# WKV weights of an RWKV block from one difference per step, in a patch-embedding tower on one Trainium2 core

## The chip, the core and the metric

The kernel runs on one core of a Trainium2 chip. The metric is device time in microseconds of one launch. Engines are named as in the profile: PE (TensorE, matrix products), DVE (VectorE), ACT (ScalarE), POOL (GpSimd), SP (SyncE, here only DMA).

## What is computed

16 images of 96x96 pixels become 36 tokens each of width 256; after a layernorm comes one RWKV block (time mixing, channel mixing), then a quantised gated feed-forward. The change touches the WKV recurrence of the time mixing only. For each channel, with a decay w (negative) and a bonus u, it goes over the tokens t of an image:

```
ww  = u + kt;            qq  = max(pp, ww)
e1  = exp(pp - qq);      e2  = exp(ww - qq)
y   = (e1 * aa + e2 * vt) / (e1 * bb + e2)
ww2 = pp + w;            qq2 = max(ww2, kt)
e1b = exp(ww2 - qq2);    e2b = exp(kt - qq2)
aa, bb, pp = e1b * aa + e2b * vt,  e1b * bb + e2b,  qq2
x   = x + (sigmoid(xr @ Wr.T) * y) @ Wo.T
```

Behind it stand a second layernorm, a time shift, two mixes, and the channel mixing: `x + sigmoid(xr @ Wrec.T) * (relu(xk @ Wkey.T)^2 @ Wval.T)`.

## The kernel before, in words

Channels lie on the 128 partitions, in two blocks (FB = 2). The 576 tokens are cut in two halves of 8 images (CH = 2), so that a tile of one half has 128 x 576 elements: two channel blocks of 288 tokens. The tiles of the recurrence are padded by one column per image (37 for 36), so that one scan instruction goes through all images and channel blocks of a half; the pad column starts an image anew. `now(t, c)` is a tile without the pad, `before(t, c)` the same shifted by one token.

Each engine has its list of calls in the order written in its block, and goes through it strictly in this order; semaphores (`wait_ge`, `then_inc`) link the engines. No planner is at work. The PE list has warm-up products between (`warm_wkv`, `warm_mix`), which write a bank that nobody reads; `warm_wkv` waits in between for `weight_ready` and `den_ready`.

The recurrence of half c in before, DVE unless said otherwise:

- `maxima(c)` (L718): a scan that gives pp for every token.
- `exponents(c)`: two instructions (L725, one per channel block) for ww2 - qq2 into `ex[0]`, and one over both blocks (L727) for kt - qq2 into `ex[1]`.
- `bonus_exponents(c)`: two instructions (L733) for ww - pp into `gain`.
- ACT: `exps01(c)` (L442), one Exp over both `ex` tiles (1152 elements); `gain_out(c)` (L446), one Exp over `gain` (576).
- `weight_state(c)` (L743), a scan for bb, needs `exps01`; `denominator(c)` (L754) needs the gain and bb; `arrival(c)` (L739) e2b * v; `value_state(c)` (L748), a scan for aa; `joint(c)` (L769) needs the denominator and ACT's `soft_exp(0, c)` (L429); then `logsig`, `numerator`, and `rwkv(c)` (L786), which gives PE's `wkv_out(c)` its operand.
- PE's products go to `residual(c)` (L792). The second layernorm is: squares on ACT (L363, L365), their sum on PE (L1182), `rstd(1, c)` on ACT (L373 Ln, L382 Exp), `normalise(1, c)` on DVE (L696), `affine(1, c)` on ACT (L390, one instruction per channel block), `shift(1, c)` on DVE (L706), `mix(1, c, 0)` and `mix(1, c, 1)` on DVE (L712). The first mix is the operand of PE's `receptance(c)`, the second of `keys(c, ...)` (both L1077).

Layernorm 1 of the other half, its mixes and the preparation of the feed-forward weights (`block_maxima(i)`, L613, a reduction of 128 x 1536 elements, `round_weights`, `rescale` and others) are put between these calls on DVE. On ACT the order around the recurrence is, for half 0: `rstd(0,1)`, `exps01(0)`, `affine(0,1)`, `value_out(0)` (L400), `gain_out(0)`, `soft_abs(0,0)` (L421), `soft_exp(0,0)` (L429), `joint_log(0)`; for half 1: `rstd(1,0)`, `affine(1,0)`, `exps01(1)`, `soft_abs(0,1)`, `value_out(1)`, `gain_out(1)`.

Of the kernel before, what the change touches and what calls it, by code (L numbers as in the profile page):

```python
# [14 lines left out]
P = 128  # L15
D = 256
FB = D // P
# [37 lines left out]
def build(nc, patches_d, vecs_d, wtok_d, wk_d, wv_d, wr_d, wo_d, wrec_d, wkey_d, wval_d, wgate_d, wup_d,  # L55
# [3 lines left out]
    ALU = mybir.AluOpType  # L59
# [4 lines left out]
    with ctx:  # L64
        def sb(name, *shape, dtype=fp32):
            return ctx.enter_context(nc.sbuf_tensor(name, list(shape), dtype))

        def sem(name):
            return ctx.enter_context(nc.semaphore(name))
# [24 lines left out]
        eps1 = sb("eps1", P, 1)  # L94
        eps2 = sb("eps2", P, 1)
        wneg = sb("wneg", P, FB)
        floor = sb("floor", P, FB)
        wo_sum = sb("wo_sum", P, FB)
        wo_mean = sb("wo_mean", P, FB, P)
# [22 lines left out]
        kp = padded(0)  # L122
# [28 lines left out]
        def rows(t):  # L151
# [47 lines left out]
        kp_ready, v_ready, abs_ready, ea_ready, soft_ready, logsig_ready, sig_r_ready = (  # L199
            sem(n) for n in ("kp_ready", "v_ready", "abs_ready", "ea_ready", "soft_ready", "logsig_ready",  # L200
                             "sig_r_ready"))
        pp_ready, first_ready, arg0_ready, arg1_ready, diff_ready, exp01_ready, gain_ready = (
            sem(n) for n in ("pp_ready", "first_ready", "arg0_ready", "arg1_ready", "diff_ready", "exp01_ready",
                             "gain_ready"))
        ev_ready, weight_ready, value_ready, den_ready, bonus_ready, num_ready = (
            sem(n) for n in ("ev_ready", "weight_ready", "value_ready", "den_ready", "bonus_ready", "num_ready"))
        rneg_ready, joint_ready, lnden_ready, rw_ready = (
# [32 lines left out]
        def now(t, c, b=None):  # L240
            return t[:, c, :, 1:TP] if b is None else t[:, c, b * CI:(b + 1) * CI, 1:TP]

        def before(t, c, b=None):
            return t[:, c, :, 0:TOK] if b is None else t[:, c, b * CI:(b + 1) * CI, 0:TOK]
# [101 lines left out]
        def _(act):  # L346
# [90 lines left out]
                act.activation(cols(ea, c), cols(ea, c), ACT.Exp).then_inc(sig_r_ready, 1)  # L437

            def exps01(c):
                act.wait_ge(arg0_ready, FB * (c + 1))  # L440
                act.wait_ge(arg1_ready, c + 1)
                act.activation(now(ex01, c), now(ex01, c), ACT.Exp).then_inc(exp01_ready, 1)  # L442

            def gain_out(c):
                act.wait_ge(diff_ready, FB * (c + 1))
                act.activation(now(gain, c), now(gain, c), ACT.Exp).then_inc(gain_ready, 1)  # L446

            def joint_log(c):
                act.wait_ge(joint_ready, c + 1)
# [28 lines left out]
            square(0, 1)  # L478
            rstd(0, 1)
            exps01(0)  # L480
            affine(0, 1)
            value_out(0)
            gain_out(0)
            soft_abs(0, 0)
            soft_exp(0, 0)
            joint_log(0)
# [122 lines left out]
        def _(dve):  # L609
# [89 lines left out]
            def outer_norm(c):  # L699
                dve.wait_ge(rstd_ready, c + 1)  # L700
                dve.tensor_tensor(cols(x0, c), cols(dev, c), twice(lnr[:, c, 0, :]), ALU.mult)\
                    .then_inc(x0_ready, 1)
# [18 lines left out]
            def exponents(c):  # L721
                dve.wait_ge(pp_ready, c + 1)
                for b in range(FB):

                    dve.scalar_tensor_tensor(now(ex[0], c, b), before(pp, c, b), wneg[:, b:b + 1],  # L725
                                             now(pp, c, b), ALU.add, ALU.subtract).then_inc(arg0_ready, 1)
                dve.tensor_tensor(now(ex[1], c), now(kp, c), now(pp, c), ALU.subtract).then_inc(arg1_ready, 1)  # L727

            def bonus_exponents(c):
                dve.wait_ge(pp_ready, c + 1)  # L730
                for b in range(FB):

                    dve.scalar_tensor_tensor(now(gain, c, b), now(kp, c, b), first[:, b:b + 1],  # L733
                                             before(pp, c, b), ALU.add, ALU.subtract).then_inc(diff_ready, 1)

            def arrival(c):
                dve.wait_ge(exp01_ready, c + 1)
# [11 lines left out]
                    .then_inc(value_ready, 1)  # L749

            def denominator(c):
                dve.wait_ge(gain_ready, c + 1)
                dve.wait_ge(weight_ready, c + 1)
                dve.scalar_tensor_tensor(imgs(den, c), now(gain, c), GAIN_TOP, before(bb, c), ALU.min, ALU.add)\  # L754
                    .then_inc(den_ready, 1)

            def numerator(c):
                dve.wait_ge(gain_ready, c + 1)
                dve.wait_ge(v_ready, c + 1)
                dve.scalar_tensor_tensor(imgs(num, c), now(gain, c), GAIN_TOP, imgs(v, c), ALU.min, ALU.mult)\  # L760
                    .then_inc(bonus_ready, 1)
                dve.wait_ge(bonus_ready, c + 1)
                dve.wait_ge(value_ready, c + 1)
                dve.tensor_tensor(imgs(num, c), imgs(num, c), before(aa, c), ALU.add).then_inc(num_ready, 1)
# [64 lines left out]
            dve.wait_ge(wneg_ready, 1)  # L829
            dve.tensor_scalar(wneg[:, :], wneg[:, :], -1.0, None, ALU.mult).then_inc(wneg_ready, 1)  # L830
            dve.wait_ge(wneg_ready, 2)
            dve.memset(wseg[:, :, :, 1:TP], 0.0).then_inc(wseg_ready, 1)
            dve.wait_ge(wseg_ready, 1)
            for b in range(FB):
# [11 lines left out]
            out_centre()  # L846
            deviation(0, 1)
            maxima(0)
            outer_norm(0)
            exponents(0)  # L850
            normalise(0, 1)
            bonus_exponents(0)
            weight_state(0)
            shift(0, 1)
            denominator(0)
            arrival(0)
            joint(0)
            value_state(0)
# [5 lines left out]
            mix(0, 1, 2)  # L864
            maxima(1)
            residual(0)
            block_maxima(1)
            bonus_exponents(1)
            normalise(1, 0)
            exponents(1)  # L870
            shift(1, 0)
            mix(1, 0, 0)
            weight_state(1)
# [561 lines left out]
```

## Time and profile before

| what | value |
|---|---|
| median of 3 runs | 150.28 us (149.94 to 150.38) |
| span of the profiled execution, first to last instruction | 148.3 us |
| what the median has over that span | 1.98 us |
| busy: PE, DVE, ACT, POOL | 128.8, 120.2, 84.3, 22.9 us |
| granted TensorE clock, mean over the span | 0.954 of full speed |

The profile gives the span of one execution; its own time stands beside it only as one of the three above. In the rows below times are microseconds from the start of the span. A timeline row is start, duration, engine, line, operation, tiles and shapes, number of instructions; instructions of one line that follow each other are merged (x2), and in brackets stands the idle time before the row and what ended it. An instruction often starts before the one ahead of it on its engine has ended; what counts for the length of a queue is the time from start to start. All tiles of the recurrence are parts of one tensor, `arena`, so they are told apart by their lines.

### The profile page before, as it was taken

What the parts mean: (1) busy time and instruction counts of PE and PEld (TensorE: products, weight loads), DVE (VectorE), ACT (ScalarE), POOL (GpSimd) and SP (SyncE); (2) the same over time, 40 slices, a digit from 0 to 9 for tenths busy, and PEclk for the clock granted to TensorE, in tenths of its full rate; (3) what the DMA queues carried; (4) which work ended last, traced back from release to release, by engine and by line L of the source; (5) the groups of instructions that cost most, each with busy time, mean ns of one, the idle gap of its engine ahead of it and who ended that gap; (6) DMA issues with size and microseconds to landing.
All of it is one profiled execution on the core that took longest, in us unless ns stands there. A gap on an engine that the chain in (4) does not pass through costs nothing.

```text
span 148.3 us, 1983 instructions
## 1 busy us (share of the span) xinstructions
PE 128.8 (87%) x691; PEld 101.8 (69%) x691; DVE 120.2 (81%) x227; ACT 84.3 (57%) x161; POOL 22.9 (15%) x36
## 2 busy tenths in 40 slices
PE   6999989997699999999999998999998146676992
PEld 6867757895377677777777776678786036565781
DVE  0043598999999999689999969996589958999982
ACT  0312723875446869770578128966689597944400
POOL 3000000000000000000000000000069989750000
PEclk9999999999999999999999999999999855579999
DMA  4999993000000000000000000000000000000004
GB/s 142 335 379 420 426 411 139 0 0 0 0 2 0 7 0 0 0 0 0 0 0 4 0 0 0 0 4 2 0 0 0 0 0 4 0 0 0 0 0 159
DMA packets 4040, 9.03 MB, mean 61 GB/s; under 512 B 576, under 2 KB 2624, under 8 KB 3776
## 3 DMA queue, kind: packets, MB, share of 16 engines
q1 hardware_dynamic: 3024, 8.13, 14.4%
q10 hardware_dynamic: 1008, 0.80, 1.6%
q8 instruction: 5, 0.08, 0.2%
q14 instruction: 3, 0.02, 0.1%
HBM read 8.34 MB, written 0.59 MB: 60 GB/s over the span
## 4 chain that ended last, share of the span: by engine, by line
PE 54%; DVE 26%; POOL 7%; ACT 6%; issue 4%; DVEq 0%; POOLq 0%; ACTq 0%
PE ps L1077 16%; PE ps L1257 10%; PE ps L1339 4%; PE ps L1334 4%; PE ps L1335 4%; PE ps L1095 4%; PE ps L1086 4%; POOL arena L318 3%; PE ps L1168 3%; DVE mx L1019 3%; PE ps L1182 2%; POOL arena L326 2%; DVE arena L1023 2%; POOL arena L331 2%; DVE ffn_lo L659 2%
## 5 line engine op out<-in xcount | busy, mean ns | idle before, releaser
L1168 PE MATMUL ps<-mean_w 128*128 128x128 f32 x136 | 20.9, 319 | 3.8 <-POOL arena L342 1.4
L1168 PEld LDWEIGHTS ps<-mean_w 128*128 128x128 f32 x136 | 20.0, 232 | 5.0 <-POOL arena L342 1.8
L318 POOL TENSOR_SCALAR arena<-arena,fac 128x576 int16<-128x576 f32 x5 | 5.9, 1180 | 69.2 <-DVE fac L942 69.2
L1077 PE MATMUL ps<-xk,wkey 128*128 128x288 f32 x64 | 16.1, 407 | 0.0
L1257 PE MATMUL ps<-front,wval 128*128 128x288 f32 x64 | 16.0, 406 | 0.0
L1077 PEld LDWEIGHTS ps<-xk,wkey 128*128 128x128 f32 x64 | 12.1, 190 | 3.6 <-issue 0.4
L1257 PEld LDWEIGHTS ps<-front,wval 128*128 128x128 f32 x64 | 12.2, 190 | 3.4
L564 ACT ACTIVATE arena<-ps,wrow 128x288 f32<-128x288 f32 x24 | 11.6, 498 | 4.3 <-PE ps L1339 4.3
L1334 PE MATMUL ps<-x_hi,ffn_hi 128*128 128x288 f16 x48 | 12.7, 286 | 0.2 <-DVE x_hi L960 0.2
L1335 PE MATMUL ps<-x_hi,ffn_lo 128*128 128x288 f16 x48 | 12.7, 286 | 0.0
L463 ACT ACTIVATE front<-ps 128x288 f32<-128x288 f32 x16 | 6.6, 411 | 8.8 <-PE ps L1077 8.6
L1339 PE MATMUL ps<-x_lo,ffn_hi 128*128 128x288 f16 x48 | 9.8, 286 | 0.0
L1320 PE MATMUL ps<-ident,mx 128*128 128x128 f32 x5 | 1.9, 383 | 7.8 <-DVE mx L923 7.7
L827 DVE TENSOR_SCALAR floor<-vecs 128x2 f32<-128x2 f32 x1 | 0.2, 170 | 9.0 <-DMA vecs<-vecs_dram 9.0
L1334 PE MATMUL ps<-arena,ffn_hi 128*128 128x288 f16 x24 | 6.9, 286 | 0.5 <-DVE arena L1052 0.5
L1320 PEld LDWEIGHTS ps<-ident,mx 128*128 128x128 f32 x5 | 0.8, 153 | 9.3 <-DVE mx L923 9.3
L456 ACT ACTIVATE ffn_hi<-ps 128x512 f16<-128x512 f32 x9 | 4.8, 591 | 4.0 <-PE ps L1152 4.0
L1339 PE MATMUL ps<-arena,ffn_hi 128*128 128x288 f16 x24 | 6.9, 286 | 0.1
L1335 PE MATMUL ps<-arena,ffn_lo 128*128 128x288 f16 x24 | 6.9, 286 | 0.0
L1152 PE MATMUL ps<-ident,ffn_raw 128*128 128x128 f32 x36 | 6.2, 322 | 0.4 <-DVE ffn_lo L659 0.4
L968 DVE TENSOR_REDUCE mx<-arena 128x1 f32<-128x576 f32 x6 | 4.4, 751 | 2.6 <-ACT arena L564 2.5
L312 POOL TENSOR_TENSOR arena<-arena,floor 128x16 f32<-128x16 f32 x2 | 0.6, 290 | 36.9 <-ACT arena L395 36.9
(164 smaller groups left out, 314.4 us busy)
## 6 DMA issues: line engine op xcount, KB each, us to landing
wkey<-wkey_dram SPq DMA_DIRECT2D x1, 1024.0 KB, 10.4
wval<-wval_dram SPq DMA_DIRECT2D x1, 1024.0 KB, 12.4
front<-patches_dram SPq DMA_DIRECT2D x6, 144.0 KB, 4.1
front<-patches_dram SPq DMA_DIRECT2D x1, 864.0 KB, 6.3
front<-wtok_dram ACTq DMA_DIRECT2D x6, 128.0 KB, 4.2
ffn_raw<-wgate_dram SPq DMA_DIRECT2D x1, 768.0 KB, 8.4
ffn_raw<-wup_dram SPq DMA_DIRECT2D x1, 768.0 KB, 13.8
ffn_raw<-wdown_dram SPq DMA_DIRECT2D x1, 768.0 KB, 15.1
```

Of the source, the lines that this page charges most:

```text
L318: pool.tensor_scalar(dst[:, m, :], src[:, m, :], fac[:, i:i + 1], 0.0, ALU.mult, ALU.add)\
L463: act.activation(hidden[:, m, c * CT:(c + 1) * CT], bank(KEYB[m % 2]), ACT.Relu)\
L564: act.activation(dst[:, m, c * CT:(c + 1) * CT], bank(TILEB[(CH * m + c) % 6]), ACT.Copy, scale=wrow[:, i, m:m + 1]).then_inc(ready, 1)
L1077: last = pe.matmul(dst, w[:, k, m * P:(m + 1) * P], src[:, c, k, :], start=(k == 0), stop=(k == blocks - 1))
L1086: last = pe.matmul(bank(TOKB[0] + m), wtok[:, k, m * P:(m + 1) * P], patches[:, 0, k, :], start=(k == 0), stop=(k == PK - 1))
L1095: last = pe.matmul(bank(TOKB[c] + m), wtok[:, k, m * P:(m + 1) * P], patches[:, c, k, :], start=(k == 0), stop=(k == PK - 1))
L1152: last = pe.transpose(ps[:, WTB[g], j * P:(j + 1) * P], ffn_raw[:, i, (m * kb + k) * P:(m * kb + k + 1) * P], ident[:, :])
L1168: pe.matmul(ps[:, b, 0:P], mean_w[:, :], mean_w[:, :], start=True, stop=True)
L1257: last = pe.matmul(bank(VALB[c] + m), wval[:, k, m * P:(m + 1) * P], hidden[:, k, c * CT:(c + 1) * CT], start=(k == 0), stop=(k == HK - 1))
L1334: pe.matmul(dst, w[0][:, k, ws], hi(k, c), start=start and k == ks[0], stop=False)
L1335: pe.matmul(dst, w[1][:, k, ws], hi(k, c), start=False, stop=False)
L1339: last = pe.matmul(dst, w[0][:, k, ws], lo(k, c), start=False, stop=stop and k == ks[-1])
```

## The change

One difference d = kt - w - pp is formed per token on DVE, into `gain` (two instructions per half). ACT makes relu(d) into `ex[0]` and relu(-d) into `ex[1]`, then one Exp with scale -1 over both, and the gain as exp(d + bonus), per channel block with a bias of bonus = u + w, a new tile of two columns filled once by DVE at the start. On ACT the gain now follows the exponential in half 0. On DVE `block_maxima(1)` moves from behind `residual(0)` to ahead of `weight_state(0)`, `exponents` moves in both halves, and `denominator(0)` goes ahead of `shift(0,1)`.

```diff
 def exps01(c):
-    act.wait_ge(arg0_ready, FB * (c + 1))
-    act.wait_ge(arg1_ready, c + 1)
-    act.activation(now(ex01, c), now(ex01, c), ACT.Exp).then_inc(exp01_ready, 1)
+    act.wait_ge(diff_ready, FB * (c + 1))
+    for j in range(2):
+        act.activation(now(ex[j], c), now(gain, c), ACT.Relu, scale=(1.0, -1.0)[j]).then_inc(arg_ready, 1)
+    act.wait_ge(arg_ready, 2 * (c + 1))
+    act.activation(now(ex01, c), now(ex01, c), ACT.Exp, scale=-1.0).then_inc(exp01_ready, 1)
 def gain_out(c):
-    act.wait_ge(diff_ready, FB * (c + 1))
-    act.activation(now(gain, c), now(gain, c), ACT.Exp).then_inc(gain_ready, 1)
+    if c == 0:
+        act.wait_ge(bonus_vec_ready, 1)
+    act.wait_ge(exp01_ready, c + 1)
+    for b in range(FB):
+        act.activation(now(gain, c, b), now(gain, c, b), ACT.Exp, bias=bonus[:, b:b + 1])\
+            .then_inc(gain_ready, 1)
...
 # ACT, list
             exps01(0)
+            gain_out(0)
             affine(0, 1)
             value_out(0)
-            gain_out(0)
             soft_abs(0, 0)
...
 # DVE
 def exponents(c):
     for b in range(FB):
-        dve.scalar_tensor_tensor(now(ex[0], c, b), before(pp, c, b), wneg[:, b:b + 1],
-                                 now(pp, c, b), ALU.add, ALU.subtract).then_inc(arg0_ready, 1)
-    dve.tensor_tensor(now(ex[1], c), now(kp, c), now(pp, c), ALU.subtract).then_inc(arg1_ready, 1)
-def bonus_exponents(c):
-    dve.wait_ge(pp_ready, c + 1)
-    for b in range(FB):
-        dve.scalar_tensor_tensor(now(gain, c, b), now(kp, c, b), first[:, b:b + 1],
-                                 before(pp, c, b), ALU.add, ALU.subtract).then_inc(diff_ready, 1)
+        dve.scalar_tensor_tensor(now(gain, c, b), now(kp, c, b), wneg[:, b:b + 1],
+                                 before(pp, c, b), ALU.subtract, ALU.subtract).then_inc(diff_ready, 1)
...
 # DVE, at the start
+            dve.tensor_tensor(bonus[:, :], first, wneg[:, :], ALU.add).then_inc(bonus_vec_ready, 1)
...
 # DVE, list
             maxima(0)
+            exponents(0)
             outer_norm(0)
-            exponents(0)
             normalise(0, 1)
-            bonus_exponents(0)
+            block_maxima(1)
             weight_state(0)
+            denominator(0)
             shift(0, 1)
-            denominator(0)
             arrival(0)
...
             maxima(1)
             residual(0)
-            block_maxima(1)
-            bonus_exponents(1)
+            exponents(1)
             normalise(1, 0)
-            exponents(1)
             shift(1, 0)
```

## Rows read from the trace of the kernel before

**Rows 1.** The windows view, PE alone: length, busy (instructions), granted clock, DMA.

```profile
50.71:87.00 36.29, 36.29 (x151) 1.00 0.00 1
```

**Rows 2.** The chain that ended last, in order of time: start, us, what.

```profile
48.56 12.08 PE ps L1077 x48
```

**Rows 3.** Timeline of DVE in half 0: start, us, line, operation, tiles, shapes.

```profile
24.26 1.39 DVE L718 TENSOR_TENSOR_SCAN arena<-wseg,arena 128x592 f32<-128x592 f32 x1 [0.39 <-POOL arena L312]
25.57 0.73 DVE L701 TENSOR_TENSOR x<-dev,lnr 128x576 f32<-128x576 f32 x1
26.22 0.94 DVE L725 SCALAR_TENSOR_TENSOR arena<-arena,wneg 128x288 f32<-128x288 f32 x2
27.08 0.75 DVE L727 TENSOR_TENSOR arena<-arena 128x576 f32<-128x576 f32 x1
27.75 0.75 DVE L696 TENSOR_TENSOR tmp<-dev,lnr 128x576 f32<-128x576 f32 x1
...
29.27 1.39 DVE L743 TENSOR_TENSOR_SCAN arena<-arena 128x592 f32<-128x592 f32 x1
...
32.61 0.75 DVE L769 SCALAR_TENSOR_TENSOR arena<-arena 128x576 f32<-128x576 f32 x1
```

**Rows 4.** Timeline of DVE in half 1.

```profile
41.94 1.75 DVE L613 TENSOR_REDUCE bmax<-ffn_raw 128x48 f32<-128x1536 f32 x1
43.60 0.94 DVE L733 SCALAR_TENSOR_TENSOR arena<-arena,vecs 128x288 f32<-128x288 f32 x2
44.48 0.76 DVE L696 TENSOR_TENSOR xv<-dev,lnr 128x576 f32<-128x576 f32 x1
...
46.69 0.75 DVE L706 TENSOR_TENSOR dm<-hn 128x576 f32<-128x576 f32 x1
47.47 0.95 DVE L712 SCALAR_TENSOR_TENSOR xr<-dm,vecs,hn 128x288 f32<-128x288 f32 x2
48.34 1.38 DVE L743 TENSOR_TENSOR_SCAN arena<-arena 128x592 f32<-128x592 f32 x1
49.63 0.93 DVE L712 SCALAR_TENSOR_TENSOR xk<-dm,vecs,hn 128x288 f32<-128x288 f32 x2
...
57.45 0.70 DVE L786 TENSOR_TENSOR tmp<-arena 128x576 f32<-128x576 f32 x1
```

**Rows 5.** Timeline of ACT in half 0.

```profile
26.96 0.69 ACT L382 ACTIVATE lnr<-lnr 128x576 f32<-128x576 f32 x1
27.92 1.17 ACT L442 ACTIVATE arena<-arena 128x1152 f32<-128x1152 f32 x1 [0.28 <-DVE arena L727]
...
30.03 0.63 ACT L400 ACTIVATE arena<-ps 128x576 f32<-128x576 f32 x1
30.56 0.67 ACT L446 ACTIVATE arena<-arena 128x576 f32<-128x576 f32 x1
31.14 0.63 ACT L421 ACTIVATE arena<-ps 128x576 f32<-128x576 f32 x1
31.80 0.69 ACT L429 ACTIVATE arena<-arena 128x576 f32<-128x576 f32 x1
```

**Rows 6.** Timeline of ACT in half 1.

```profile
44.00 0.45 ACT L382 ACTIVATE lnr<-lnr 128x288 f32<-128x288 f32 x1
45.28 1.15 ACT L390 ACTIVATE hn<-xv,vecs 128x288 f32<-128x288 f32 x2 [0.83 <-DVE xv L696]
```

**Rows 7.** The page, DMA share in 40 slices, in tenths.

```profile
DMA  4999993000000000000000000000000000000004
```

**Rows 8.** Timeline of PE around the recurrences.

```profile
27.77 6.78 PE L1168 MATMUL ps<-mean_w 128*128 128x128 f32 x56
...
58.54 2.10 PE L1077 MATMUL ps<-tmp,wo 128*128 128x288 f32 x8
```

**Rows 9.** Timeline of DVE at the start, with idle time and releaser.

```profile
11.20 0.52 DVE L670 TENSOR_SCALAR h<-ps,vecs 128x288 f32<-128x288 f32 x1 [0.41 <-PE ps L1086]
```

**Rows 10.** The windows view, PE alone, late in the kernel.

```profile
114.50:118.10 3.60, 0.00 (x1) 0.94 0.00 0
```

More of the change, by code:

```diff
@@ L96, in build @@
         wneg = sb("wneg", P, FB)
+        bonus = sb("bonus", P, FB)
         floor = sb("floor", P, FB)
@@ L201, in build @@
                              "sig_r_ready"))
-        pp_ready, first_ready, arg0_ready, arg1_ready, diff_ready, exp01_ready, gain_ready = (
-            sem(n) for n in ("pp_ready", "first_ready", "arg0_ready", "arg1_ready", "diff_ready", "exp01_ready",
-                             "gain_ready"))
+        pp_ready, first_ready, arg_ready, diff_ready, exp01_ready, gain_ready, bonus_vec_ready = (
+            sem(n) for n in ("pp_ready", "first_ready", "arg_ready", "diff_ready", "exp01_ready", "gain_ready",
+                             "bonus_vec_ready"))
         ev_ready, weight_ready, value_ready, den_ready, bonus_ready, num_ready = (
@@ L751, in denominator @@
             def denominator(c):
-                dve.wait_ge(gain_ready, c + 1)
+                dve.wait_ge(gain_ready, FB * (c + 1))
                 dve.wait_ge(weight_ready, c + 1)
@@ L757, in numerator @@
             def numerator(c):
-                dve.wait_ge(gain_ready, c + 1)
+                dve.wait_ge(gain_ready, FB * (c + 1))
                 dve.wait_ge(v_ready, c + 1)
```

## The prediction

> **What bounds the kernel now.** I read the page's lines of slices first, then the chain that ended last, then PE's windows, then the timelines of DVE and ACT in the stretch that the edits touch. The reader is to see three things. From 50.71 to 87 us PE is busy for 36.29 of 36.29 us [rows 1], and the chain runs on it from 48.56 [rows 2]: here nothing matters but when the stretch starts. Before that, between the first scan of the maxima at 24.26 and the mixes at 47.47 and 49.63, the chain runs on DVE, instruction after instruction, and hardly an idle time stands in its rows [rows 3, 4]. ACT works beside it and waits for it. The stretch of PE starts when `mix(1,0,0)` has made the receptance's operand (PE at 48.56) and `mix(1,0,1)` the keys' operand (PE at 50.71). Both are DVE work behind the WKV of half 0 and the layernorm of half 1. So the question is when these two mixes come out.
>
> **What the change removes.** Per half DVE loses the two half-tile subtractions of L725 or L733 (issue to issue 0.86 us, from 26.22 to 27.08; 0.88 from 43.60 to 44.48) and the L727 subtraction (0.67, from 27.08 to 27.75) [rows 3, 4]: 1.53 us, and 3.06 us in both halves. `block_maxima(1)` (1.66, from 41.94 to 43.60) is kept and moved from half 1 to half 0. If DVE were never to wait, the keys would start 3.06 us earlier. But in the changed order DVE waits, and I walk both halves.
>
> **What it adds to ACT.** Two Relus of 576 elements. The trace has none from SBUF to SBUF; the nearest row is the Exp of L446 at the same shape, which held the engine 0.58 us until the next issue and took 0.67; the PSUM-sourced L400 held it 0.53 [rows 5]. I take 0.58 each, between 0.53 and 0.69. The gain becomes two Exps of 288 elements with a bias from a tile: without such an operand one takes 0.45 [rows 6], and a pair of L390, with two of them each, takes 1.15 with its tail, 1.04 to the next issue [rows 6]. I take 0.40 each from issue to issue, between 0.35 and 0.52. The Trainium skill (ScalarE: Activation LUTs, What ACT_TABLE_LOAD costs) says that each operand read from a [128,1] pointer lengthens an ACTIVATE by about 93 ns; an estimate by that page is 0.54 us for one with its tail, against the 0.51 that my 0.40 amounts to with an overlap of 0.11; no row shown here has this form. An instruction on ACT that needs its predecessor's result starts 0.03 to 0.04 us after its end (L421 to L429), and DVE starts 0.12 us after an ACT result (L429 ends at 32.49, the joint starts at 32.61) [rows 3, 5].
>
> **Half 0, DVE.** The scan ends at 25.65. `exponents` now stands directly behind it and needs it: 25.70 instead of the 25.57 at which `outer_norm` slid in; 0.86 and then 0.65 for `outer_norm` bring DVE to 27.21. `normalise(0,1)` can't start before the ACT row of L382 ends at 27.65, so it starts at 27.75 as before, a wait of 0.54. Behind it 0.67, then `block_maxima` 1.66: DVE is free at 30.08.
>
> **Half 0, ACT.** Issue of L382 at 26.96, the Relus at 27.55 and 28.13, the last ends at 28.82; the Exp of 1152 elements (1.17, L442) from 28.86 to 30.03. `weight_state` starts at 30.15 instead of 29.27: +0.88. The moved `block_maxima` lies almost wholly beside this ACT chain, so it costs nothing more; its data had to be there early, and the page's DMA line is at nothing from the eighth slice, 26 us, on [rows 7]. Then ACT: gains from 30.07 to 30.87, `affine(0,1)` 1.04 to 31.91, `value_out` 0.53 to 32.44, `soft_abs` 0.66 to 33.10, `soft_exp` 0.69 to 33.79, and `joint(0)` on DVE at 33.91, against 32.61: **+1.30**. DVE itself would be there at 33.60 (denominator from 31.59, since it now follows the scan that it needs, then three times 0.67): the joint waits for ACT.
>
> **Between the halves** all is passed on: value state, numerator, `rwkv(0)`, PE's output product, `maxima(1)`, `residual(0)`, each 1.30 later. DVE would issue `exponents(1)` at 43.24.
>
> **Half 1.** Here the second cost lies. In before the latency between the residual and its reciprocal deviation (squares on ACT, sum on PE, Ln and Exp on ACT, the last one, L382, ending at 44.45) was filled by `block_maxima` and the gain's subtractions: DVE came to `normalise(1,0)` at 44.48, with no wait [rows 4, 6]. Now that Exp ends at 45.75 and DVE has only 0.86 us of work, to 44.10: it waits 1.73 us, and `normalise(1,0)` is at 45.84. In before L725 and L727 also filled the time of `affine(1,0)` (1.15, from 45.28). Now nothing does: `normalise` ends at 46.60, `affine` runs 46.63 to 47.78, and `shift(1,0)` starts at 47.88 instead of 46.69, after a wait of 1.38. `mix(1,0,0)` is at 48.66, the receptance on PE at 49.75, both +1.19. The Relus stand behind `affine(1,0)` on ACT: 47.67 and 48.25, the last ends at 48.93; the Exp of 1152 from 48.97 to 50.14; `weight_state(1)` at 50.26 instead of 48.34, **+1.92**, after a wait of 0.73. `mix(1,0,1)`, which the keys need, is queued behind it on DVE (1.29 later, as 48.34 to 49.63): the keys start at 52.63 instead of 50.71, **+1.92**.
>
> Check by DVE's account: waits of 0.13 + 0.54 + 0.07 + 0.15 + 0.31 + 1.73 + 1.38 + 0.73 = 5.0 us, less the 3.06 us of work that went: 2.0, which is the same within the roundings.
>
> **After the keys start** nothing gives it back: PE has no idle time up to 87 [rows 1], so all of it moves as a block. The cover of `wkv_out(1)` holds: `rwkv(1)` ended at 58.15 and PE took its product at 58.54 [rows 4, 8]; DVE's recurrence moves by at most 1.92 and so does PE, with 0.39 between them. DVE's weight preparation lies beside PE there. The one new DVE instruction at the start (`bonus`, two elements, some 0.06 to 0.17 us) ends ahead of `embed(0,1)`, which waited 0.41 us for PE [rows 9]; no cost. If that cover were gone it would cost 0.17 at most.
>
> **Sum.** The profiled span is 148.3 us; the median of the runs shown, 150.28, is 1.98 above it, for what lies around the span, and I leave that as it is. 148.3 + 1.9 = 150.2 us of span, **152.2 us** of time. With Relus at 0.53 and gains at 0.35 it is 151.9; with Relus at 0.69 and gains at 0.52 half 0 takes 0.46 more and half 1 0.2 more, 152.9.
>
> **Rivals.**
> *A, faster: DVE's issue stays the only limit.* For it: DVE is gapless before and 3.06 us of its work go. The mechanism's price: if only the two waits for a reciprocal deviation stay (0.54 and 1.73) and the ACT chain behind `exponents` and `affine` is covered, the keys start 3.06 - 2.27 = 0.8 us earlier, 149.5 us. It decides as soon as all waits together are below 3.06 us. Against it: the ACT rows leave it no place, the 1.17 us Exp alone follows two Relus where it had followed none. Chance 0.06.
> *B, no change (within 0.3%, 0.45 us, about what a measurement of this kernel can tell).* Waits of 3.1 us in sum, as when `affine(1,0)` and the exponential were covered by something that I have not seen. 150.3 us, chance 0.05.
> *C, only part of the loss.* If half 0 passes on just DVE's own account, +0.13 + 0.54 + 0.13 (1.66 moved in, 1.53 out) = 0.8 instead of 1.30, the sum is 151.7, inside the forecast's own range; 151.1 if `weight_state(1)` does not wait. Chance 0.10 for below 151.6.
> *D, slower by much more: PE's clock falls between the halves.* It is granted in full in the stretch to 87, but after PE stood still from 114.5 to 118.1 it had begun to fall [rows 1, 10]. In the changed kernel the warm-up products run to 30.5, 31.6 to 35.3 (28 pairs in 6.78 us [rows 8]) and then PE waits to 36.95, 1.6 us, and again about 1.5 us ahead of the output product. That is less than half of the pause that cost the clock. If it fell to its lower level of the two (1.2 GHz, not 2.4), `key_head(1)` and `wkv_out(0)`, each 8 of the products that the chain row shows at 0.25 us, would take 2 us more each, on the chain: 156 us. The Trainium skill (TensorE: Matmul & The Clock Gate, HAM oscillation) warns that waits between bursts bring the half-rate clock back so that each burst starts cold; the trace agrees for the long pause. Chance 0.04.
>
> **How the numbers follow.** Forecast with its own range (151.6 to 152.9): 0.75; C 0.10, A 0.06, B 0.05, D 0.04. The range for 8 in 10 takes in most of C and the price bounds: 151.1 to 153.1. Faster by over 0.3%: 0.07 (A and a rest). Same: 0.06. Slower: 0.87.
>
> **What would show it.** In the changed trace: `normalise(1,0)` with an idle time of 1.7 us released by ACT's L382 line; `shift(1,0)` with 1.3 to 1.4 us released by the affine line; `weight_state(1)` waiting about 0.7 us for the Exp of 1152; `joint(0)` near 33.9; Relus of 0.68 us; the keys on PE at 52.6, gapless from there; span 150.2. DVE's busy time falls by about 3 us and ACT's rises by 3. Wrong would be: a normalise or shift without a wait, keys before 50.7, a clock below full ahead of 87 us, or a PE stretch of other length than before.

## The result

The changed kernel took 153.69 us (median of 4, 152.58 to 153.77), before 150.25 on the same chip (149.94 to 150.38): ratio 1.0196, 95% interval 1.0153 to 1.0239. It is slower, as forecast, but by 3.4 us between the medians (2.9 by the ratio) and not by 1.9: the median lies above the stated range. Medians and spreads are over all executions; the ratios are estimates of their own and not quotients of these medians. The ratios leave out five slow executions, over 1.5% above the fastest of their kernel (two of `h0_only`, one each of `bm_hole`, `again2` and the old kernel beside `again2`), without which no median here would move by more than 0.2 us. The profiled execution is the shortest of the four, 152.58 us with a span of 150.6; the others had spans of 151.6 to 151.9.

First the stretch that the prediction walked. Timeline of DVE of the changed kernel (in brackets: idle time and what ended it); lines have moved: L725 is the maxima, L732 the one difference, L620 `block_maxima`, L742 and L747 the scans, L768 the joint, L703 `normalise`, L713 `shift`, L719 the mixes.

```profile
24.50 1.39 DVE L725 TENSOR_TENSOR_SCAN arena<-wseg,arena 128x592 f32<-128x592 f32 x1 [0.38 <-POOL arena L313]
...
27.92 0.76 DVE L703 TENSOR_TENSOR tmp<-dev,lnr 128x576 f32<-128x576 f32 x1 [0.38 <-ACT lnr L383]
28.60 1.75 DVE L620 TENSOR_REDUCE bmax<-ffn_raw 128x48 f32<-128x1536 f32 x1
30.27 1.39 DVE L742 TENSOR_TENSOR_SCAN arena<-arena 128x592 f32<-128x592 f32 x1
...
34.21 0.76 DVE L768 SCALAR_TENSOR_TENSOR arena<-arena 128x576 f32<-128x576 f32 x1 [0.35 <-ACT arena L430]
...
43.56 0.94 DVE L732 SCALAR_TENSOR_TENSOR arena<-arena,wneg 128x288 f32<-128x288 f32 x2
46.09 0.76 DVE L703 TENSOR_TENSOR xv<-dev,lnr 128x576 f32<-128x576 f32 x1 [1.59 <-ACT lnr L383]
48.06 0.76 DVE L713 TENSOR_TENSOR dm<-hn 128x576 f32<-128x576 f32 x1 [1.21 <-ACT hn L391]
...
50.40 1.39 DVE L742 TENSOR_TENSOR_SCAN arena<-arena 128x592 f32<-128x592 f32 x1 [0.60 <-ACT arena L445]
51.71 0.92 DVE L719 SCALAR_TENSOR_TENSOR xk<-dm,vecs,hn 128x288 f32<-128x288 f32 x2
```

The waits of half 1 are those of the forecast: 1.59 us ahead of `normalise(1,0)` where [rows 4] had none, 1.21 ahead of `shift(1,0)`, 0.60 ahead of `weight_state(1)`. (The view counts a wait from the end of the instruction before; from the time at which DVE could have issued, the three are 1.7, 1.3 and 0.7.) In half 0 `weight_state(0)` starts at 30.27, when `block_maxima(1)` and ACT's exponential (end 30.23) are both done, and the joint waits for ACT.

Timeline of ACT of the same kernel (L443 are the Relus, L445 the Exp of both, L452 the gains with their bias, L430 `soft_exp`, L391 `affine`, L426 `soft_neg`):

```profile
27.80 1.24 ACT L443 ACTIVATE arena<-arena 128x576 f32<-128x576 f32 x2
29.07 1.16 ACT L445 ACTIVATE arena<-arena 128x1152 f32<-128x1152 f32 x1
30.33 0.96 ACT L452 ACTIVATE arena<-arena,bonus 128x288 f32<-128x288 f32 x2
31.19 1.13 ACT L391 ACTIVATE hn<-tmp,vecs 128x288 f32<-128x288 f32 x2
...
33.42 0.69 ACT L430 ACTIVATE arena<-arena 128x576 f32<-128x576 f32 x1
...
46.88 1.14 ACT L391 ACTIVATE hn<-xv,vecs 128x288 f32<-128x288 f32 x2 [0.83 <-DVE xv L703]
47.93 1.24 ACT L443 ACTIVATE arena<-arena 128x576 f32<-128x576 f32 x2
49.20 1.16 ACT L445 ACTIVATE arena<-arena 128x1152 f32<-128x1152 f32 x1
...
52.19 0.64 ACT L426 ACTIVATE xr<-ps 128x576 f32<-128x576 f32 x1
```

Two Relus and the exponential, 27.80 to 30.23, stand where [rows 5] had the exponential alone, and the gains follow at once. In half 1 the Relus (47.93) stand behind `affine(1,0)` (46.88), and all that follows, down to `soft_neg(1)`, ends at 52.84.

Timeline of PE (L1075 is the product helper; xr,wrec is the receptance, xk,wkey are the keys):

```profile
49.95 2.18 PE L1075 MATMUL ps<-xr,wrec 128*128 128x288 f32 x8 [0.43 <-DVE xr L719]
52.93 8.00 PE L1075 MATMUL ps<-xk,wkey 128*128 128x288 f32 x32 [0.80 <-ACT xr L426]
```

The keys start at 52.93. The first scan is at 24.50, 0.24 later than in [rows 3], which the change has no part in. Counted from the first scan the keys start at 28.43 instead of 50.71 - 24.26 = 26.45: **+1.98 us** in the stretch of the change. From there to the end of the span it is 97.7 us in after and 97.6 in before. So this execution is explained: 0.24 from the start, 1.98 from the change. The other three took 1.0 to 1.2 us more, and their spans are 1.0 to 1.3 longer.

### The profile page after: what moved, and what is told of

Same layout as the page of the kernel before. It is cut to its first block, busy times and chain, and to the rows that moved or that the text cites. A ratio compares the mean times of both kernels' runs of the same rounds, so it can differ in the third digit from the quotient of the medians.

```text
span 150.6 us, 1983 instructions
## 1 busy us (share of the span) xinstructions
PE 129.7 (86%) x691; PEld 102.8 (68%) x691; DVE 117.9 (78%) x222; ACT 87.0 (58%) x167; POOL 22.9 (15%) x36
## 4 chain that ended last, share of the span: by engine, by line
PE 57%; DVE 18%; ACT 13%; POOL 7%; issue 4%; DVEq 0%; POOLq 0%; ACTq 0%
PE ps L1075 18%; PE ps L1255 10%; PE ps L1337 4%; PE ps L1332 4%; PE ps L1333 4%; PE ps L1093 4%; PE ps L1084 4%; POOL arena L319 3%; PE ps L1180 3%; PE ps L1166 3%; DVE mx L1017 3%; POOL arena L327 2%; DVE arena L1021 2%; POOL arena L332 2%; DVE ffn_lo L666 2%
## 5 line engine op out<-in xcount | busy, mean ns | idle before, releaser
L1166 PE MATMUL ps<-mean_w 128*128 128x128 f32 x136 | 21.8, 329 | 4.7 <-POOL arena L343 1.4
L1166 PEld LDWEIGHTS ps<-mean_w 128*128 128x128 f32 x136 | 20.9, 240 | 5.8 <-POOL arena L343 1.8
L1075 PE MATMUL ps<-xk,wkey 128*128 128x288 f32 x64 | 16.1, 407 | 0.8 <-ACT xr L426 0.8
L1075 PEld LDWEIGHTS ps<-xk,wkey 128*128 128x128 f32 x64 | 12.1, 190 | 4.5 <-issue 1.2
L1318 PE MATMUL ps<-ident,mx 128*128 128x128 f32 x5 | 1.8, 353 | 6.9 <-DVE mx L921 6.8
L1318 PEld LDWEIGHTS ps<-ident,mx 128*128 128x128 f32 x5 | 0.7, 143 | 8.4 <-DVE mx L921 8.4
## 6 DMA issues: line engine op xcount, KB each, us to landing
wkey<-wkey_dram SPq DMA_DIRECT2D x1, 1024.0 KB, 10.3
```

The costliest lines, as they stand in the source:

```text
L1075: last = pe.matmul(dst, w[:, k, m * P:(m + 1) * P], src[:, c, k, :], start=(k == 0), stop=(k == blocks - 1))
L1166: pe.matmul(ps[:, b, 0:P], mean_w[:, :], mean_w[:, :], start=True, stop=True)
```

## The experiments

**Is the loss where the waits are? Each half alone, and the moved maxima.** `h0_only` has the new code and order in half 0, without the maxima, and the old half 1 with them. `h1_only` has the old half 0 and the new half 1, with the maxima in DVE's wait of half 1. `bm_hole` is the changed kernel with the maxima in that wait.

```diff
 # h0_only, DVE list, half 1
-            exponents(1)
+            block_maxima(1)
+            bonus_exponents(1)          # two subtractions, as before
             normalise(1, 0)
+            exponents_old(1)            # three, as before
 # h1_only: half 0 as in the kernel before; half 1
             exponents(1)
+            block_maxima(1)
             normalise(1, 0)
 # bm_hole: the changed kernel, and
             normalise(0, 1)
-            block_maxima(1)
...
             exponents(1)
+            block_maxima(1)
             normalise(1, 0)
```

> The change in half 0 only (with its order of exponents, outer_norm, denominator and gain); half 1 by the code and order of before, block_maxima(1) behind residual(0) as before. Theory: the joint of half 0 is 1.3 to 1.4 us later than before and all behind it: 150.25 + 1.4 = 151.6 us, of it nothing from half 1. Rival (half 1 carries the loss): within 0.5 of 150.25. If an execution of 1.1 us more belongs to half 0, some runs lie near 152.7.

> The change in half 1 only, half 0 by the code and order of before; residual(0), exponents(1), block_maxima(1), normalise(1,0), so that the wait for the reciprocal deviation is filled. Theory: shift(1,0) about 0.1 us earlier than before, the Relus behind affine(1,0) make weight_state(1) 0.6 us late, keys start +0.6 to +0.7 (by the mix or by soft_neg on ACT): 150.9 us. Rival (half 1 gains where its hole is filled, DVE has 1.53 us less): 149.5 or below.

> The changed kernel with block_maxima(1) taken out of half 0 and put behind exponents(1), where DVE waits 1.59 us for the reciprocal deviation. If the waits set the time: half 0 is bound by ACT, so weight_state(0) and joint(0) stay where they are, normalise(1,0) moves by under 0.1 us, and the time is the changed kernel's within 0.2 us. Rival (the maxima in half 0 hold DVE up): 1 us or more faster than the changed kernel, at 151.5 or below.

> The changed kernel once more, unaltered. Its profiled execution took 152.58 us (span 150.6), three others 153.62 to 153.77 (spans 151.6 to 151.9), where before lies within 0.44 us. Theory 1 (the waits explain +2.0, and 1.1 us more comes in most executions from one place, PE's granted clock between the halves): about 153.7 in most executions, and a profile of such an execution shows a clock below full between 28 and 50 us. Theory 2 (the 1.1 us more comes with a later start, from the loads): the stretch from the first scan to the keys is as in the first profile, and the first scan is 1 us later. Theory 3 (chance, the kernels are +2.2 apart): 152.5 in most executions.

On one chip, against 150.88 us of before (23 executions, 149.93 to 151.93): `h0_only` 152.42, ratio 1.0086 (1.0054 to 1.0117); `h1_only` 151.43, 1.0051 (1.0023 to 1.0079); `bm_hole` 152.57, 1.012 (1.0074 to 1.0165); the unaltered changed kernel (`again`) 152.88, 1.0174 (1.0116 to 1.0231). The medians are coarse, since executions of one kernel differ by 0.8 to 3.1 us. The traces are sharper. First scan on DVE and first keys on PE, of `h0_only`, `h1_only` and `bm_hole`:

```profile
24.61 1.39 DVE L735 TENSOR_TENSOR_SCAN arena<-wseg,arena 128x592 f32<-128x592 f32 x1 [0.38 <-POOL arena L314]
```
```profile
52.43 7.76 PE L1099 MATMUL ps<-xk,wkey 128*128 128x288 f32 x31
```
```profile
24.61 1.39 DVE L734 TENSOR_TENSOR_SCAN arena<-wseg,arena 128x592 f32<-128x592 f32 x1 [0.38 <-POOL arena L314]
```
```profile
51.67 8.00 PE L1098 MATMUL ps<-xk,wkey 128*128 128x288 f32 x32 [0.81 <-ACT xr L427]
```
```profile
24.00 1.39 DVE L725 TENSOR_TENSOR_SCAN arena<-wseg,arena 128x592 f32<-128x592 f32 x1 [0.39 <-POOL arena L313]
```
```profile
52.42 7.76 PE L1075 MATMUL ps<-xk,wkey 128*128 128x288 f32 x31 [0.81 <-ACT xr L426]
```

From scan to keys: 27.82, 27.06 and 28.42 us, against 26.45 of before and 28.43 of the whole change. Half 0 costs 1.37, half 1 0.61, and they add up to the 1.98. `block_maxima(1)` costs nothing in either place: in half 0 it lies beside ACT, and in half 1 it fills a wait that otherwise stays empty. In `bm_hole` its `normalise(1,0)` (L703) follows without idle time, 21.58 us behind the first scan as against 21.59 in after, and the keys gain 0.01 us:

```profile
45.58 0.76 DVE L703 TENSOR_TENSOR xv<-dev,lnr 128x576 f32<-128x576 f32 x1
```

The loss is ACT's chain, not the place of the maxima. The rival of each of the three fell. Of the theories on `again`, the first (a low clock between the halves) fell: its trace has the clock in full from 26 to 54 us; the others are taken up below.

**Is it the Relus on ACT?** `relu_dve` keeps the lists and makes the relus on DVE.

```diff
-                for j in range(2):
-                    act.activation(now(ex[j], c), now(gain, c), ACT.Relu, scale=(1.0, -1.0)[j]).then_inc(arg_ready, 1)
+                    dve.tensor_scalar(now(ex[j], c), now(gain, c), (1.0, -1.0)[j], 0.0, ALU.mult, ALU.max)\
+                        .then_inc(arg_ready, 1)    # in exponents(c), behind the difference
```

> The changed kernel with both relus on DVE (tensor_scalar, 576 elements each, directly behind the difference) and none on ACT; the order of all lists unaltered. Theory (ACT's two Relus, 1.16 us, are what delays the exponential): in half 1 weight_state(1) no longer waits and soft_neg(1) comes 1.2 us earlier, keys about 0.7 us earlier; in half 0 DVE has about 0.9 us more to do and block_maxima(1) now lies on its path, so the joint stays where it is: changed kernel - 0.7 = about 152.2 on the lower kind of execution 151.8. Rival (the order of the lists makes the loss, not where the relus run): within 0.2 us of the changed kernel.

152.23 us against 150.61 of before on its chip, 1.0132 (1.0096 to 1.0168). Its DVE (L733 are the relus, L748 is `value_state(0)`) and its keys on PE, and `value_state(0)` of the kernel before:

```profile
24.17 1.39 DVE L722 TENSOR_TENSOR_SCAN arena<-wseg,arena 128x592 f32<-128x592 f32 x1 [0.38 <-POOL arena L313]
...
26.57 0.83 DVE L733 TENSOR_SCALAR arena<-arena 128x576 f32<-128x576 f32 x2
...
34.49 1.39 DVE L748 TENSOR_TENSOR_SCAN arena<-arena 128x592 f32<-128x592 f32 x1
```
```profile
51.69 8.00 PE L1076 MATMUL ps<-xk,wkey 128*128 128x288 f32 x32
```
```profile
33.28 1.39 DVE L748 TENSOR_TENSOR_SCAN arena<-arena 128x592 f32<-128x592 f32 x1
```

From the first scan (24.17) to the keys (51.69) it is 27.52 us: 0.91 less than the changed kernel, 0.7 expected, nearly all of it in half 1. In half 0 `value_state` stands 10.3 us behind the first scan, where it stood 10.4 in after (34.89 behind 24.50) and 9.0 in before (33.28 behind 24.26). So 0.91 of the 1.98 hangs on the Relus being on ACT, and what is left, 1.07, is a half 0 that still costs 1.3 and a half 1 that is 0.2 faster than before. In half 0 DVE now has hardly any idle time from the first scan to `value_state`: the relus and the moved maxima lie in its own path, so this run does not show what the Relus on ACT cost there. The pair takes 0.83 us on DVE, 1.24 on ACT.

**Can the saving be had?** `v2` and `steady_v3` have the relus on DVE and other orders; `v2` moves `block_maxima(1)` behind `rwkv(1)` and `round_weights(0)` behind `residual(1)`. Both take the maxima out of half 0. The heart of both:

```diff
 # v2, DVE
             normalise(1, 0)
+            weight_state(1)
             shift(1, 0)
             mix(1, 0, 0)
-            weight_state(1)
...
             rwkv(1)
+            block_maxima(1)
+            residual(1)
             round_weights(0)
-            residual(1)
 # steady_v3 (and v2), ACT
-            affine(1, 0)
             exps01(1)
+            affine(1, 0)
             soft_abs(0, 1)
+            soft_neg(1)
             value_out(1)
             gain_out(1)
-            soft_neg(1)
 # steady_v3, DVE
-            block_maxima(1)
             weight_state(0)
-            denominator(0)
             shift(0, 1)
             arrival(0)
+            denominator(0)
+            value_state(0)
             joint(0)
-            value_state(0)
...
             normalise(1, 0)
+            block_maxima(1)
             shift(1, 0)
```

> A version meant to take the saving on DVE without the waits: relus on DVE; block_maxima(1) behind rwkv(1), where PE sets the pace; half 0: value_state ahead of the joint; half 1: the exponential on ACT ahead of affine(1,0), weight_state(1) ahead of shift(1,0) in the wait for affine, soft_neg(1) ahead of value_out(1). Walked by the rows of before: joint of half 0 later but mix(0,1,0) 0.3 earlier, receptance(0) on PE at 48.6, keys directly behind it at 50.6: 2 us faster than the changed kernel and level with before, 150.1 (149.6 to 150.6) against 150.25 of before. Rival (ACT is the limit in half 0 whatever the order): 151 or more.

> A version with the relus on DVE, in an order that leaves few waits: half 0 weight_state, shift(0,1), arrival, denominator, value_state, joint, gain on ACT behind value_out as before; half 1 block_maxima(1) in the wait for affine(1,0), the exponential on ACT ahead of affine(1,0), soft_neg(1) ahead of value_out(1); with the same two additions. Walked by the rows: half 0 0.4 us earlier than before, half 1 0.2 to 0.3 us earlier at the keys: steady_before - 0.25. Rival (DVE's shorter list is again eaten by waits for ACT): steady_before or above.

`v2` missed by 3.5 us: 153.66. From scan (25.75) to keys (52.50) it is 26.75, 0.3 above before, where the walk had it level. Behind the keys the moved reduction, `residual(1)` and `round_weights(0)` (L633, 62.80) stand ahead of `fold_squares(1,1)`, which ends at 64.92, and PE, gapless there in [rows 1], waits for it:

```profile
64.97 0.75 PE L1207 MATMUL ps<-sq,mean_w 128*128 128x288 f32 x2 [0.64 <-ACT front L473]
```

From keys to end it is 99.0 us and not 97.6, with this wait and a second fall of the clock near the end in it, and the profiled execution also started 1.5 us late (both below). `steady_v3` got its order right:

```profile
25.38 1.39 DVE L723 TENSOR_TENSOR_SCAN arena<-wseg,arena 128x592 f32<-128x592 f32 x1 [0.39 <-POOL arena L313]
```
```profile
51.51 8.00 PE L1077 MATMUL ps<-xk,wkey 128*128 128x288 f32 x32
```

That is 26.13 us, 0.32 less than before (0.25 expected). The time does not show it: 150.75 against 150.73 of `steady_before` (below), and 0.999 (0.9965 to 1.0014) of before. Eased of 1.6 us of DVE work in both halves together, the kernel comes out level.

**Where do the other 1.1 us come from?** One source is the clock near the end. The trace of `again` fell on an execution of 154.79 us. Its timeline of PE near the end, behind the fourth broadcast of a maximum (L1166 warm-up products, L1318 the fifth broadcast), and the windows with the granted clock behind PE's busy time:

```profile
130.60 2.94 PE L1166 MATMUL ps<-mean_w 128*128 128x128 f32 x24 [1.47 <-POOL arena L343]
136.74 0.48 PE L1318 MATMUL ps<-ident,mx 128*128 128x128 f32 x1 [3.20 <-DVE mx L921]
```
```profile
129.00:132.00 3.00, 1.53 (x13) 1.00 0.00 0
132.00:135.00 3.00, 1.55 (x14) 1.00 0.00 0
135.00:138.00 3.00, 1.26 (x6) 0.63 0.00 0
138.00:141.00 3.00, 3.00 (x15) 0.50 0.00 0
```

The same of the changed kernel's first trace:

```profile
130.30 5.28 PE L1166 MATMUL ps<-mean_w 128*128 128x128 f32 x24 [1.42 <-POOL arena L343]
136.45 0.32 PE L1318 MATMUL ps<-ident,mx 128*128 128x128 f32 x1 [0.86 <-DVE mx L921]
```
```profile
132.00:135.00 3.00, 3.00 (x16) 0.50 0.00 0
135.00:138.00 3.00, 2.14 (x17) 0.96 0.00 0
138.00:141.00 3.00, 2.45 (x19) 1.00 0.00 0
```

In both the clock has fallen to the lower level (0.50) in a lull, a stretch in which PE has little work, before. In after it comes back at about 135, behind 5.28 us of warm-up products at half speed, and stays. In `again` it comes back early, at about 129; the same 24 products then take 2.94 us, PE stands still for 3.20, and the clock falls a second time, so that the last products of the down projection start at half speed. From the keys (53.21) to the end it is 99.6 us instead of 97.7: 1.9 us. A fixed number of warm-up products is a shorter bridge when the clock is high. The traces of `h0_only`, `relu_dve`, `v2` and `delay_before` show the early return too (the same 24 products in 2.94 or 2.95 us); where the second low spell is short it costs 0.4 to 0.5 us (98.0 to 98.1 us from keys to end). When the keys start doesn't decide it: in `h0_only` they start at 52.43 and the clock falls a second time, in `bm_hole` at 52.42 and it doesn't (97.7 us to the end).

The other source is the start. In the traces of all kernels the first scan stands between 23.8 and 25.8 us, in the four of the changed kernel between 24.02 and 24.79. `v2`'s is the latest; its timeline of DVE at the start, against that of after:

```profile
10.79 0.17 DVE L827 TENSOR_SCALAR floor<-vecs 128x2 f32<-128x2 f32 x1 [10.79 <-DMA vecs<-vecs_dram]
...
12.70 0.52 DVE L674 TENSOR_SCALAR h<-ps,vecs 128x288 f32<-128x288 f32 x1
```
```profile
8.64 0.17 DVE L826 TENSOR_SCALAR floor<-vecs 128x2 f32<-128x2 f32 x1 [8.64 <-DMA vecs<-vecs_dram]
...
9.07 0.16 DVE L831 TENSOR_TENSOR bonus<-vecs,wneg 128x2 f32<-128x2 f32 x1
...
11.45 0.52 DVE L677 TENSOR_SCALAR h<-ps,vecs 128x288 f32<-128x288 f32 x1 [0.93 <-PE ps L1084]
```

The small load of the vectors landed at 8.6 in after and at 10.8 in `v2`. What hides `bonus` in after (0.93 us of waiting for PE, 0.41 in [rows 9]) is then gone: the instruction adds 0.09 us to this preparation (the memset starts 0.67 behind `floor` instead of 0.58 in before), and the embedding starts at once behind it. Of the 1.25 us by which it starts later, the vectors account for half: PE's own first products ended 0.62 later too (11.93 instead of 11.31).

Two pairs were to take these sources away. `tail_*` adds warm-up products in the lulls (39 more, where the expectation says 31); `steady_*` has these and issues the vectors' load third.

```diff
+            warm(13, 7)
             spread_maxima(2)
+            warm(4, 7)
...
-            warm(WARM3, 7)         # 3
+            warm(10, 7)
...
             weights(6, 9)
+            warm(5, 7)
             pe.wait_ge(prod_pool_ready, 1)
-            warm(WARM5, 7)         # 12
+            warm(22, 7)
 # steady_* also
             for j in range(PIECES):
                 act.dma_start(wtok[:, j, :], wtok_d[:, j, :]).then_inc(dma["in_wtok%d" % j], 16)
+                if j == 1:
+                    act.dma_start(vecs[:, :, :], vecs_d).then_inc(dma["in_vecs"], 16)
```

> The kernel before with 31 more warm-up products (128 x 128, results unread) in the three lulls of PE behind the up product, so that PE is busy there: 13 and 4 around the third broadcast of a maximum, 10 for 3, 5 and 22 for 12 around the fourth. Theory C (the executions differ in when the clock falls and comes back in these lulls, and what is above the fastest execution comes from there): granted clock full to the end, executions within 0.5 us beside the jitter of the first loads, median 0.3 to 1 us below that of before on this chip. Rival (the spread comes from the start alone): the same spread and the same median as before.

> The changed kernel with the same added warm-up products. Theory C: no execution 1 us or more above the fastest, tail_after minus tail_before = 2.0 to 2.1 us, what the waits of the WKV stretch give alone (keys start 1.98 later once the start of the recurrence is set equal). Rival (the executions of 1.1 and 2.2 us more belong to the changed stretch): they are still there.

> The kernel before with its small load (the vectors with the biases, decays and bonuses) issued third on ACT's queue instead of last, and with the added warm-up products of tail_before. In the profiles this load ended between 8.1 and 10.8 us, and where it ended late (v2, 10.8) DVE's preparation at the start, with the first embedding behind it, made PE wait, and all of the kernel came 1.5 us later. Theory S (the spread of the executions comes from this load): executions within 0.5 us, median at the low end of before, 149.9 to 150.3. Rival (it comes from the loads of patches and weights, or from elsewhere): the same spread, 149.9 to 151.9, and the same median 150.6.

> The changed kernel with the same two additions. Theory S: executions within 0.5 us, steady_after minus steady_before = 2.0 to 2.1 us, median about 152.2; that would mean that the forecast's 1.9 us was the cost of the changed stretch and the excess of the first measurement came from the start. Rival (the change itself costs 2.5 us or more in most executions): 152.8 or above.

> The change in half 0 only, with the same two additions. Theory: steady_before + 1.4 us, no second group of executions 1.2 us apart as h0_only had (151.2, 152.3 to 152.6, 153.6), since that came with the clock late in the kernel. Rival: two groups again.

Measured: `tail_before` 150.61 (before 150.61), `tail_after` 152.75, 1.0149 (1.0114 to 1.0185); `steady_before` 150.73 (before 150.74), `steady_after` 153.07, 1.0148 (1.012 to 1.0176), `steady_h0` 152.13, 1.0093 (1.0066 to 1.0121). The mean granted clock was 0.998 to 1.0 in all of their executions, and from keys to end their traces have 97.6 to 97.7 us, as in after. So the difference of a pair is 2.1 and 2.3 us, and `steady_h0` lies 1.4 above its pair's base: near the sizes that the traces gave, 2.0 and 1.4. The executions of `h0_only` had lain in groups (151.2, 152.3 to 153.0, 153.6); the six of `steady_h0` lie from 151.84 to 152.59. For before the warm-up products bring nothing, against my expectation. The spread did not go away in `tail_*` (152.10 to 153.62), so the clock is not its only source. In `steady_before` it shrank (150.34 to 151.20), but the median did not fall. Its PE timeline has a wait for a piece of the first weights, `wtok`, that the traces of before and `tail_before` don't have; that the earlier vectors push these pieces back is argued from it and not shown by itself:

```profile
10.78 1.24 PE L1087 MATMUL ps<-front 128*128 128x288 f32 x4 [0.87 <-DMA front<-wtok_dram]
```

The theory that the vectors alone set the spread fell; the pieces of `wtok` do it as well.

**Does the second fall belong to the change?** `delay_before` is the kernel before with a dead reduction of 1.67 us between `arrival(0)` and `joint(0)`:

```diff
             arrival(0)
+            dve.tensor_reduce(scratch, ffn_raw[:, 0, :] ..., AX.X, ALU.max, apply_absolute_value=True)
             joint(0)
```

> The kernel before, nothing of the change, with one dead reduction of 128 x 1536 (1.67 us, result unread) on DVE between arrival(0) and joint(0). Everything behind it moves by 1.67. Theory C2 in the form that any shift of the tail against the clock's rhythm can bring the second fall: executions near 151.7 to 152.3 and a second group 1.1 to 2.2 us above it. Rival (the second fall belongs to the changed stretch's own gaps of PE): one group, median of before + 1.7.

> The changed kernel unaltered, on another chip, for the groups of its executions and one more trace. In the traces of again, h0_only and relu_dve PE's clock came back early in the lulls near the end (about 128.8), the 12 warm-up calls of L1166 then ran in 2.9 us instead of 4.5 to 5.3, PE stood still 3.2 us behind them instead of 0.9 to 1.7, and the clock fell a second time, on the last products. Theory C2: the executions lie in groups, near 152.6 (no second fall), and 1.1 to 2.2 us above it (short or long second fall); a trace of the upper group shows L1166 x24 in 2.9 us and a clock at half ahead of the last products, one of the lower group L1166 x24 in 4.4 us or more. Rival: a trace of an upper execution shows the same tail as the lower, and its excess ahead of the first scan.

> The same once more: one more trace and more executions. Expected as for again2.

> The changed kernel with the added warm-up products, on the same chip as again2. Theory C2: clock full to the end, no execution of the upper groups, median of again2 minus this one 0.3 to 1 us. Rival: same spread and same median.

Against 150.94 of before on that chip: `again2` 153.49 (151.96 to 154.96), `again3` 152.42 (152.20 to 153.80), `tail_after2` 152.56 (152.21 to 154.30), `delay_before` 154.0 (151.89 to 154.16), 1.0157 (1.0106 to 1.0209). Its median is 3.1 us above before for a delay of 1.67, but by the ratio the difference is 1.6 to 3.2 us, so an excess over the delay is not clear of noise. Its trace shows the early return near the end, and a thing that no other trace here has: the clock falls between the halves, which was rival D. Timeline of PE and windows of `delay_before`:

```profile
36.86 2.86 PE L1080 MATMUL ps<-xk,wk 128*128 128x288 f32 x8 [2.75 <-DVE xk L713]
40.52 4.18 PE L1080 MATMUL ps<-tmp,wo 128*128 128x288 f32 x8 [0.80 <-DVE tmp L787]
```
```profile
34.00:38.00 4.00, 1.25 (x6) 1.00 0.00 0
38.00:42.00 4.00, 3.20 (x8) 0.53 0.00 0
42.00:46.00 4.00, 4.00 (x12) 0.62 0.01 2
```

After a stretch of 34 to 38 with 1.25 us of work (a wait of 2.75 us in it) the clock is at half from about 38, and the output product of half 0 takes 4.18 us, where that of half 1 took 2.10 at full clock [rows 8]. From scan (23.82) to keys (54.14) it is 30.32 us, 3.87 more than before for a delay of 1.67. So 2.2 us of this execution's excess arise there, and only 0.5 behind the keys (98.1 us for 97.6). In the changed kernel the longest wait there is 1.71 us, and none of its 20 executions has the lowered mean clock (0.933 in this one, 0.955 in all of those), so nothing shows D in it. Where D did happen it cost 2.2 us and not the 4 of its price.

`tail_after2` had the clock in full in all six executions, and two of them still took 153.37 and 154.30 us: executions that long do not need a second fall of the clock, against the theory that it was put to. `again2` and `again3` gave traces of short executions (151.96 and 152.20), with the tail of after. None of the changed kernel's executions of 153.1 to 153.8 was caught in a trace. Over all chips the changed kernel had 20 executions: 9 from 151.96 to 152.65, 8 from 153.13 to 153.80, 3 from 154.79 to 154.96. Of 78 executions of before one is above 152.02. The first four of the changed kernel had three in the middle group, and the four of before beside them were short ones (150.25, on the other chips 150.6 to 150.9). Elsewhere the unaltered changed kernel was 2.0 us (`again`) and 2.1 us (`again2` and `again3` together) above before, so part of the first 3.4 is the luck of four executions. What is shown is that a second fall of the clock costs 0.4 to 1.9 us and that the start moves the whole kernel, by up to 1.5 us between traces. Which of them made each 153.7 is open, and so is whether the change makes a second fall likelier: no run shows it.

## Why the prediction was right and wrong

- **What bounds the kernel.** Right for the stretch to 87 us. The keys' start also set the rest of the span in the two first traces (97.6 and 97.7 us behind it), but not in every execution (99.6 in `again`).
- **Half 0.** Right: the joint +1.36 from the first scan where 1.30 was forecast. The Relus took 0.58 from issue to issue as priced, the gains 0.43 instead of 0.40.
- **The moved maxima cost nothing.** Right with the Relus on ACT, by `bm_hole` in both places.
- **Half 1.** Right in place and size: `normalise`, `shift`, `weight_state` and the mix each within 0.1 us of the walk once the start is taken off. DVE's busy time fell by 2.3 us and ACT's rose by 2.7, where about 3 was forecast for each.
- **The keys wait for the mix.** Missed, without effect. The keys were released by `soft_neg(1)` on ACT (end 52.84) and not by the mix, ready at 52.63; the wait on `rneg_ready` was in the code and I did not follow it. It cost 0.15 us, which small errors of the walk to the other side made up. In `relu_dve`, where ACT is eased, the keys follow the receptance as in before.
- **"The median is 1.98 above the span, and I leave that as it is", and all behind the keys "moves as a block".** This is the step that failed. It let one execution of before stand for all of after. What lies around the span was again 1.9 to 2.0 us; it is the spans that failed, 151.6 to 151.9 in three of four executions where 150.2 was forecast and 150.6 traced. The term of the change, +1.9, measured +1.98 in the trace and 2.1 and 2.3 in the two pairs; on its first chip the median was +3.4. The block behind the keys contains lulls in which the clock falls and comes back, and bridges of fixed length: it was 0.4 to 1.9 us longer in some traces. The start moved the first scan by 0.8 us among the traces of the changed kernel and more among all, while the four executions of before lay within 0.44. The range, 0.9 us above the forecast, had no term for either. Which of the two made the three long executions stays open, and some of the miss is the bad luck of these four.
- **Rivals.** A (faster) and B fell with the waits. C fell: half 0 costs 1.37, where the walk gave 1.30. D did not happen where it was put, but a fall of the clock 100 us later is one of the two terms that were missing; I had read the low slices near the end (0.94 over 3.6 us in [rows 10]) only as evidence for D. The rule cited there (the Trainium skill, TensorE: Matmul & The Clock Gate, HAM oscillation) that bursts after waits start cold is what `again` shows: 0.50 from 138 to 141 behind 3.20 us of rest. In `delay_before` the burst behind a wait of 2.75 us began at full clock and was at half from about 38, a microsecond into it, so there the order differs.

## What to carry over

Taking instructions from a busy engine brings nothing when they had filled its waits: walk the new order with the waits of every neighbour, here 3.06 us saved and, by the walk, 5.0 waited. Elementwise work that is cheap per element is dear on the engine whose chain releases the next step; here the place of the two Relus was worth 0.91 of the 1.98 us. And ask of everything behind the edit whether it always takes the same time: a stretch with lulls and fixed warm-up products need not be a rigid block, and one trace of before can't say what each execution of after will take. Four executions can't either.

## What the runs showed of the hardware

- A pair of Relus of 576 fp32 elements takes 1.24 us on ACT (L443) and 0.83 on DVE as multiply and maximum with a constant (`relu_dve`), which the earlier DVE rows of two-tensor work (0.75 for one, [rows 3]) had not let me expect. The Trainium skill (ScalarE: Activation LUTs, Rules for kernel authors) advises relu on VectorE; the trace agrees, here in fp32.
- Two Exps of 288 with a bias tile take 0.96 us, 0.53 each, against 0.45 without ([rows 6]): the 0.09 us per pointer operand of the Trainium skill (ScalarE: Activation LUTs, What ACT_TABLE_LOAD costs) is borne out.
- 24 warm-up products took 5.28 us (after) or 2.94 (`again`) by the clock alone, and the faster they run the longer the rest behind them (0.86 against 3.20 us) that lets the clock fall again.
